# A graph attention kernel on eight cores: column factor in the values, one bound per chunk, and the order of the front rearranged

### Which function is being tuned?

```python
def _L0_gnn_ref(x, adj_a, adj_b, W_sa, a_sa, W_gcnb, b_gcnb, Wa, ba, Wb, bb):
    type_sum_a = adj_a @ x
    type_sum_b = adj_b @ x
    attn_a = jax.nn.sigmoid(jnp.concatenate([type_sum_a, x], axis=1) @ Wa.T + ba)
    attn_b = jax.nn.sigmoid(jnp.concatenate([type_sum_b, x], axis=1) @ Wb.T + bb)
    h = x @ W_sa
    Hd = h.shape[1]
    s_left = h @ a_sa[0, :Hd]
    s_right = h @ a_sa[0, Hd:]
    scores = s_left[:, None] + s_right[None, :]
    e = jnp.where(adj_a != 0, jnp.exp(-jax.nn.leaky_relu(scores, 0.01)), 0.0)
    attn = e / (jnp.sum(e, axis=1, keepdims=True) + 1e-05)
    x_a = attn @ h
    x_b = adj_b @ (x @ W_gcnb) + b_gcnb
    return jax.nn.sigmoid(attn_a * x_a + attn_b * x_b)

def _L1_gnn_ref(x, adj, weight, bias, node_w, edge_w):
    node_att = jax.nn.softmax(x @ node_w, axis=0)
    h = x @ edge_w
    e = h @ h.T
    e = jnp.where(adj > 0, e, NEG_BIG)
    edge_att = jax.nn.softmax(e, axis=1)
    combined_att = node_att * edge_att
    support = x @ weight
    output = adj * combined_att @ support
    return output + bias
h = jnp.maximum(_layernorm(x, axis=-1), 0.0)      # x: 3327 x 256, adj: 3327 x 3327, zeros and ones
x = x + _L0_gnn_ref(h, adj, adj, ...)
h = jnp.maximum(_layernorm(x, axis=-1), 0.0)
x = x + _L1_gnn_ref(h, adj, ...)
```

### Which lines change?

The column factor (`kgcol`, now `ghat`) is taken out of the bound, whose limit is then one constant, and multiplied into the values. So a bound covers 2 tiles, or a whole chunk where nothing is to be interleaved. Y and the small columns are projected together and V apart; V is kept in 32 bits over the former x tiles and scaled and split in one pass, while TensorE forms strip 0's neighbourhood sums. The exponentials of chunks 0 and 1 begin in the projections. The second layer's masks come by 13 pairs of small DMAs and are scaled in place in strips 7 to 11, and strip 0 is read one chunk earlier.

```diff
-LN_K = 6.931471805599453
+TOP, LN_K = 65536.0, 11.090354888959125
+FINE = 63.0
-GROUPS = [(SA, 256), (GC, 256), (SM, 6), (WT, 256), (ED, 256), (ND, 1)]
+GROUPS = [(GC, 256), (SM, 6), (SA, 256), (WT, 256), (ED, 256), (ND, 1)]
-    X_PARTS = [(0, 4), (4, 10), (10, 16), (16, 26)]
+    X_PARTS = [(0, 4), (4, 10), (10, 16), (16, 22), (22, 26)]
...
+        SOON = CHUNKS[1][1] + 1
+        SOON_COLS = 8
+        EXP_AT = {9: (0, 0, 3), 10: (0, 3, 6), 11: (1, 6, 9), 12: (1, 9, 11)}
+        MASK_LOAD_AT = {2 * CPS + 2 * n: n for n in range(T // 2)}
+        MASK_AT = {k: n for n, k in enumerate([k for k in range(7 * CPS, NK) if k % CPS < 3][:T // 2])}
-        FIRST_OUT = {CPS * (s + 1) + 3: s for s in range(NS - 1)}
-        SECOND_OUT = {CPS * (s + 1) + 4: s for s in range(NS - 1)}
+        FIRST_OUT = {CPS * (s + 1) + 3 - (s == 0): s for s in range(NS - 1)}
+        SECOND_OUT = {CPS * (s + 1) + 4 - (s == 0): s for s in range(NS - 1)}
... GpSimd
+                if k in MASK_LOAD_AT:
+                    a = 2 * MASK_LOAD_AT[k]
+                    for n in range(UT):
+                        w = min(SW, OWN - n * SW)
+                        pool.dma_start(mask1[:, a:a + 2, n * SW:n * SW + w], strips[n, :, a:a + 2, 0:w]).then_inc(mask1_loaded, 16)
... ScalarE
-            def vy_high(m):
-                nc.scalar.activation(yv[:, m, 0:2, 0:D], acc[m % 4][:, :].rearrange("p (q d) -> p q d", q=2), ACT.Copy, scale=V_SCALE).then_inc(vy_hi, 1)
+            def y_high(p):
+                nc.scalar.activation(yv[:, 2 * p:2 * p + 2, Y_HI, 0:D], y_banks(p)[:, :, 0:D], ACT.Copy, scale=V_SCALE).then_inc(y_hi, 1)
+                nc.scalar.activation(smraw[:, 2 * p:2 * p + 2, :], y_banks(p)[:, :, D:D + 6], ACT.Copy, scale=V_SCALE).then_inc(y_hi, 1)
+            def v_keep(p):
+                nc.scalar.activation(xall[:, 2 * p:2 * p + 2, :], v_bank(p), ACT.Copy, scale=V_SCALE).then_inc(v_raw, 1)
+            def v_high(t):
+                nc.scalar.activation(yv[:, t, V_HI, 0:D], xall[:, t, :], ACT.Copy, scale=ghat[:, t:t + 1]).then_inc(v_hi, 1)
             def split_high(k):
-                act.wait_ge(mask_ok, e_count(k))
+                act.wait_ge(mask_ok, k + 1)
-                nc.scalar.activation(x_ring[:, k % XR, 0, 0:z - a], w_ring[:, k % WR, 0:z - a], ACT.Copy, scale=KEEP).then_inc(part_hi, 1)
+                nc.scalar.activation(x_ring[:, k % XR, 0, 0:z - a], w_ring[:, k % WR, 0:z - a], ACT.Copy, scale=1.0 / (FINE + 1.0)).then_inc(part_hi, 1)
... VectorE
             def split_low(k):
-                v.tensor_tensor(x_ring[:, k % XR, 1, 0:z - a], w_ring[:, k % WR, 0:z - a], x_ring[:, k % XR, 0, 0:z - a],
-                                ALU.subtract).then_inc(part_lo, 1)
+                v.scalar_tensor_tensor(out=x_ring[:, k % XR, 1, 0:z - a], in0=x_ring[:, k % XR, 0, 0:z - a], scalar=-FINE,
+                                       in1=w_ring[:, k % WR, 0:z - a], op0=ALU.mult, op1=ALU.add).then_inc(part_lo, 1)
+            def v_low(t):
+                v.scalar_tensor_tensor(out=yv[:, t, V_CROSS, 0:D], in0=xall[:, t, :], scalar=gb[:, t:t + 1],
+                                       in1=yv[:, t, V_HI, 0:D], op0=ALU.mult, op1=ALU.subtract).then_inc(v_lo, 1)
-            def bound(k, between=iter(())):
-                for j in range(a, z):
-                    vec.wait_ge(exp_ok, s * T + j + 1)
-                    w = w_ring[:, k % WR, j - a, :]
-                    v.scalar_tensor_tensor(out=w, in0=w, scalar=kgcol[:, j:j + 1], in1=a_ring[:, k % AR, j - a, :],
-                                           op0=ALU.min, op1=ALU.mult).then_inc(mask_ok, 1)
-                    next(between, None)
-                if k < OWN_CHUNKS:
-                    v.tensor_scalar(mask1[:, a:z, s * SW:s * SW + w], a_ring[:, k % AR, 0:z - a, 0:w], MASKED, -MASKED, ALU.mult, ALU.add).then_inc(mask1_ok, 1)
+            def bound(k, between):
+                width = z - a if between is None else 2
+                for b in range(a, z, width):
+                    c = min(b + width, z)
+                    vec.wait_ge(exp_ok, s * T + c)
+                    w = w_ring[:, k % WR, b - a:c - a]
+                    ins = v.scalar_tensor_tensor(out=w, in0=w, scalar=TOP, in1=a_ring[:, k % AR, b - a:c - a],
+                                                 op0=ALU.min, op1=ALU.mult)
+                    if c == z:
+                        ins.then_inc(mask_ok, 1)
+                    if between is not None:
+                        next(between, None)
...
-            for k in range(2, NK + 5):
-                if k - 2 < NK:
-                    split_low(k - 2)
-                if k < NK:
-                    bound(k, ending)
+            for k in range(NK + 5):
+                if k == 2:
+                    split_low(0)
+                    split_low(1)
+                elif 4 <= k < NK + 2:
+                    split_low(k - 2)
+                    next(ending, None)
+                if 2 <= k < NK:
+                    bound(k, ending if live else None)
+                if k in V_AT:                      # k = 0: all 26 tiles of V
+                    for t in V_AT[k]:
+                        v_low(t)
+                if k in MASK_AT:
+                    m = mask1[:, 2 * MASK_AT[k]:2 * MASK_AT[k] + 2, :]
+                    v.tensor_scalar(m, m, MASKED, -MASKED, ALU.mult, ALU.add).then_inc(mask1_ok, 1)
... TensorE
-                for m in V_BESIDE[p]:
-                    project(m)
-                for t in range(2 * p, 2 * p + 2):
-                    small(t)
+                project_y(p)
+                project_v(p)
...
-            for m in range(V_SOON[1] + 1, T):
-                if m == V_SOON[2]:
-                    pe.wait_ge(ycols_ok, 1)
-                    near(0, 0)
-                project(m)
-            for k in range(1, CPS):
-                near(k, 0)
+            for u in range(UT):
+                for k in range(CPS):
+                    near(k, u)
+            pe.wait_ge(vcols_ok, 2)
             for k in range(CPS):
-                near(k, 1)
-                if k == 0:
-                    pe.wait_ge(g_lo, 1)
+                pe.wait_ge(v_lo, CHUNKS[k][1])
                 for u in range(UT):
                     attended(k, u)
```

More of the change, by code:

```diff
@@ L93, in build @@
         mv = sb("mv", [P, UT, 2])
-        smt = sb("smt", [P, T, 6])
+        smt, smraw = sb("smt", [P, T, 6]), sb("smraw", [P, T, 6])
         rab = sb("rab", [P, T, 2])
-        bcol, kgcol, eps_col, nodes = (sb(n, [P, T]) for n in ("bcol", "kgcol", "eps_col", "nodes"))
+        bcol, ghat, eps_col, nodes = (sb(n, [P, T]) for n in ("bcol", "ghat", "eps_col", "nodes"))
+        gb = nodes
         half_sm, inv_sa = sb("half_sm", [P, 1]), sb("inv_sa", [P, 1])
@@ L164, in build @@
         h_saved_rows = nc.dram_tensor("h_rows", [T, P, 2, D], F16, kind="Internal").ap()
-        acc = [ctx.enter_context(nc.psum_tensor(f"acc{b}", [P, 512], F32)) for b in range(6)]
+        wide = ctx.enter_context(nc.psum_tensor("acc", [P, 4 * 512], F32))
+        acc = [wide[:, b * 512:(b + 1) * 512] for b in range(4)] + [
+            ctx.enter_context(nc.psum_tensor(f"acc{b}", [P, 512], F32)) for b in range(4, 6)]
         tr = [ctx.enter_context(nc.psum_tensor(f"turn{b}", [P, 512], F32)) for b in range(2)]
@@ L191, in build @@
         q_mm, q_hi, q_lo = sem("q_mm"), sem("q_hi"), sem("q_lo")
-        mask1_ok, rows_loaded, rows_ones = (sem(n) for n in ("mask1_ok", "rows_loaded", "rows_ones"))
+        mask1_ok, mask1_loaded, rows_loaded, rows_ones = (sem(n) for n in ("mask1_ok", "mask1_loaded", "rows_loaded", "rows_ones"))
         sc_mm, mx_ok = sem("sc_mm"), sem("mx_ok")
@@ L214, in bank_w, with y_banks, v_bank @@
             return acc[2 * ((i + 2) % 3) + 1]
-        def e_count(k):
-            s, a, z = chunk(k)
-            return s * T + z
+        def y_banks(p):
+            return wide[:, (p % 2) * 1024:(p % 2 + 1) * 1024].rearrange("p (u c) -> p u c", u=UT)
+        def v_bank(p):
+            return acc[4 + p % 2][:, :].rearrange("p (u d) -> p u d", u=UT)
         def split_product(psum, parts_l, parts_r):
@@ L240, in build, with under, group_tiles @@
         PAIRS = T // 2
[L241 to L247, removed]
-        FIRST_OUT = {CPS * (s + 1) + 3: s for s in range(NS - 1)}
-        SECOND_OUT = {CPS * (s + 1) + 4: s for s in range(NS - 1)}
-        OWN_CHUNKS = -(-OWN // SW) * CPS
+        LATE_HIGH = (5, 6, 7)
+        V_AT = {0: range(0, T)}
+        def under(first, size):
+            return -(-(first + size - v_at) // (D * 4)) if first + size > v_at else 0
+        V_UNDER_W = [under(r * W_BYTES, W_BYTES) for r in range(WR)]
+        V_UNDER_X = [min(T, under(WR * W_BYTES + r * X_BYTES, X_BYTES)) for r in range(XR)]
+        S_GROUPS = -(-(T - UT) // 4)
+        SOON = CHUNKS[1][1] + 1
+        SOON_COLS = 8
+        EXP_AT = {9: (0, 0, 3), 10: (0, 3, 6), 11: (1, 6, 9), 12: (1, 9, 11)}
```

(170 more changed lines are left out.)

184 lines of the change are left out of this document (75 added, 109 removed).

### What did one profiled run look like?

The page is one execution under the profiler, slowest core; times in us unless marked ns, Lnnn a source line. Parts: engine busy times, 40 slices in busy tenths (PEclk is TensorE's granted clock), DMA queues, the critical chain, the costliest instruction groups (busy, mean ns, idle before and its releaser), DMA issues.

```text
span 468.9 us, 10630 instructions; the slowest of 8 cores (464.8 to 468.9 us)
## 1 busy us (share of the span) xinstructions
PE 441.8 (94%) x4083; PEld 368.6 (79%) x4083; DVE 426.2 (91%) x1101; ACT 345.4 (74%) x661; POOL 54.3 (12%) x105
## 2 busy tenths in 40 slices
PE   8597999987999999999999999999999999999697
PEld 8544665876888888888888888888888888898475
DVE  1789979999999999999999999999999997577984
ACT  1234659885998989797979797979798953647780
POOL 1135400100202010101010101010101000000000
PEclk9989999998999999999999999999999999999799
DMA  7917400461546474647474646565565211910001
GB/s 179 276 33 104 91 3 0 57 92 22 86 87 96 76 117 77 104 64 130 63 129 64 127 66 116 78 107 84 104 90 102 30 47 43 249 47 1 2 1 36
DMA packets 31442, 38.47 MB, mean 82 GB/s; under 512 B 1920, under 2 KB 22304, under 8 KB 31392
## 3 DMA queue, kind: packets, MB, share of 16 engines
q0 software_dynamic: 9360, 22.16, 31.8%
q1 hardware_dynamic: 21264, 14.69, 11.1%
q10 hardware_dynamic: 768, 0.95, 0.9%
HBM read 56.11 MB, written 3.83 MB: 128 GB/s over the span
## 4 chain that ended last, share of the span: by engine, by line
DVE 46%; ACT 23%; PE 20%; issue 6%; DMA 3%; SPq 0%; ACTq 0%; DVEq 0%
DVE work L808 14%; DVE work L690 10%; ACT work L422 9%; ACT work L430 7%; PE acc L226 5%; DMA work<-in_x 3%; PE acc L1296 3%; PE acc L1172 3%; PE acc L1184 2%; DVE mix L847 2%; ACT hrow L368 2%; DVE yv L955 2%; ACT ht L377 2%; DVE hparts L684 1%; DVE stats L871 1%
## 5 line engine op out<-in xcount | busy, mean ns | idle before, releaser
L1172 PE MATMUL acc<-yv,work 128*128 128x258 f16 x1352 | 171.9, 274 | 6.2 <-DVE mix L847 6.2
L1184 PE MATMUL acc<-yv,work 128*128 128x257 f16 x1352 | 169.8, 273 | 1.5 <-DVE work L690 1.4
L808 DVE SCALAR_TENSOR_TENSOR work<-work,kgcol 128x256 f32<-128x256 f32 x338 | 156.2, 472 | 0.0
L1172 PEld LDWEIGHTS acc<-yv,work 128*128 128x128 f16 x1352 | 130.7, 97 | 27.3 <-DVE mix L847 8.3
L1184 PEld LDWEIGHTS acc<-yv,work 128*128 128x128 f16 x1352 | 131.1, 97 | 20.4 <-DVE work L690 2.3
L422 ACT ACTIVATE work<-work,bcol 128x256 f32<-128x256 f32 x338 | 141.7, 501 | 4.4 <-DVE work L690 3.9
L690 DVE TENSOR_TENSOR work<-work 128x1280 f16<-128x1280 f32 (+1 forms) x65 | 99.5, 1531 | 1.4 <-ACT work L430 1.4
L430 ACT ACTIVATE work<-work 128x1280 f16<-128x1280 f32 (+1 forms) x65 | 84.9, 1307 | 17.1 <-DVE work L808 17.1
L317 POOL DMA_DIRECT2D work<-in_strips x65 | 34.9, 537 | 267.4 <-PE acc L1184 144.0
L226 PE MATMUL acc<-whi,ht 128*128 128x512 f16 (+3 forms) x224 | 41.9, 278 | 7.0 <-DVE wlo L714 3.2
L226 PEld LDWEIGHTS acc<-whi,ht 128*128 128x128 f16 (+1 forms) x224 | 17.4, 98 | 21.8 <-DVE ht L678 4.0
(11 more groups left out here) (157 smaller groups left out, 514.5 us busy)
## 6 DMA issues: line engine op xcount, KB each, us to landing
work<-in_strips POOLq DMA_DIRECT2D x52, 320.0 KB, 5.5
work<-in_strips POOLq DMA_DIRECT2D x13, 384.0 KB, 4.6
xin<-in_x SPq DMA_DIRECT2D x13, 256.0 KB, 6.2
work<-h_rows SPq DMA_DIRECT2D x2, 1536.0 KB, 11.6
h_rows<-hparts SPq DMA_DIRECT2D x13, 128.0 KB, 2.0
work<-in_x SPq DMA_DIRECT2D x2, 768.0 KB, 16.4
work<-in_x SPq DMA_DIRECT2D x1, 1280.0 KB, 18.2
h_rows<-whi SPq DMA_DIRECT2D x7, 128.0 KB, 2.0
```

Of the source, the lines that this page charges most:

```text
L808: v.scalar_tensor_tensor(out=w, in0=w, scalar=kgcol[:, j:j + 1], in1=a_ring[:, k % AR, j - a, :], op0=ALU.min, op1=ALU.mult).then_inc(mask ...
L1172: nc.tensor.matmul(bank_a(i)[:, 0:D + 2], a_ring[:, k % AR, j - a, c], yv[:, j, (Y_HI, Y_LO)[q], :], start=(j == 0 and q == 0), stop=(j == ...
L1184: mm = nc.tensor.matmul(bank_w(i)[:, 0:D + 1], x_ring[:, k % XR, q, j - a, c], yv[:, j, (V_HI, V_CROSS)[q], 0:D + 1], start=(j == 0 and q ...
```

### How long did it take before?

| | before |
|---|---|
| time, median of 3 | 470.75 us (470.58 to 471.07) |
| profiled execution | 470.71 us |
| its span, slowest core | 468.9 us |
| granted TensorE clock, mean of each core | 0.982 to 0.989 |
| PE / DVE / ACT busy | 94% / 91% / 74% |
| chain that ended last, by engine | DVE 46%, ACT 23%, PE 20% |
| HBM read / written | 56.11 MB / 3.83 MB |

### Did it help?

Change in run time: -1.7%.

The changed kernel takes 462.55 us (median of 4 runs, 461.80 to 462.71) against 470.91 us before on the same chips. It is 8.4 us faster; 457.5 us were forecast, 13 us less than before. The comparison of the runs puts the ratio at 0.9831, with a 95% interval of 0.9811 to 0.9851 (the two medians alone give 0.9822); the ratios given with the experiments are of the same kind. Three runs in which half of the cores ran long at a lower clock (507.45 us of the kernel before, 492.53 and 504.55 us of the last experiment) are left out of all times here.

The account below looks back on a forecast made before the run. VectorE was taken to pace the strips at 24.0 us each, then TensorE at 23.0 to 23.2. 470.75 less 8.5 (strips) and 4.5 (front) gave 457.7 us; predicted 457.5, between 450 and 467.

Parts of the forecast that it names:

- VectorE paces the strips, and TensorE takes over: In the strips: VectorE sets the pace at 24.0 us a strip; after merging TensorE bounds at 23.0 to 23.2 us.
- Merging bounds frees VectorE, 1.4 us a strip: In the strips: chunks of five go from 1.98 to 1.72 us, of six from 2.37 to 1.98, 1.4 us less per strip.
- TensorE needs 22.8 us a strip, 23.0 to 23.2 with losses: In the strips: 208 products and 8 turns at 2.4 GHz need 22.8 us; fewer bounds to hide behind make it 23.0 to 23.2.
- The masks "give most of that back" in strips 7 to 10: 13 in-place masks on VectorE, at least 0.40 us each, three per strip, return most of the merging's gain there.
- Eight strips gain about 1 us and four some 0.2 us: Sum over the strips after merging and masks: 8 to 9 us gained.
- The front brings 3 to 5 us: Before the strips' pace: moved masks and strip 0 read a chunk earlier remove most of TensorE's 5 us wait for its first mix.
- the danger that the forecast named: In the front: V's pass delays strip 0's exponentials, TensorE idles some 10 us more, about 474 us; slower by over 0.2%: 0.10.
- The tail stays: The tail of the kernel: no change in its time.

Follow-up runs that it names:

- the last experiment: The changed kernel with one bound per tile in the strips and the limit read from a column holding 65536 for every tile: 473.5 us.

### Why was the prediction right in its direction and too large in its size?

**The main cause.** In each strip (256 rows) VectorE runs 26 bounds, one for each tile: a `scalar_tensor_tensor` that takes the minimum with a limit and multiplies by the adjacency. Before, VectorE needed 24.17 us a strip and TensorE 23.43 us. Taking the column factor out of the bound turned its limit from a [128, 1] column into a constant, and that alone shortens a bound of 256 elements from 472 to 417 ns, in the trace from one start to the next from 0.40 to 0.34 us. With 26 bounds a strip this frees some 1.6 us, VectorE drops behind TensorE, and the strip stops at TensorE's 23.43 us. The kernel before with this one operand replaced took 461.88 us, the whole change 462.55 us, the kernel before 470.9 us. The reverse holds as well: with one bound per tile and the limit read from a column the changed kernel took 473.5 us, with the constant 462.59 us.

**VectorE paces the strips, and TensorE takes over.** Right, but not for all strips. The chain of waits that ended last went from 46% VectorE and 20% TensorE to 79% TensorE. In the kernel before, VectorE was full throughout, but TensorE first had finished chunks in stock: the low half of a strip's third chunk was done 6 to 8 us before TensorE took it in strips 1 to 5 (counted from 0), and 5.6 us before from strip 6 to strip 12. Between 120 and 250 us TensorE waited once for VectorE, for 0.4 us, and up to 237 us it needed 23.4 to 23.5 us a strip, but for one strip of 26.1 us, which holds that wait and 2.1 us of other products. Only from 237 us on did the strips take 24.17 us, with one wait in each for VectorE's last instruction on a strip's bank (`mix`). Measured at the 8 short matmuls ("turns") that TensorE does once in each strip from the third on, the changed kernel is 3.1 us ahead at the first (137.1 against 140.2 us), gains 0.6 us in the next four strips, and 4.4 us in the six after them.

**Merging bounds frees VectorE, 1.4 us a strip.** The freed time was undersized and its main source was missed. The forecast took 0.66 us for a pair and left a single bound at 0.40 us; measured from start to start are 0.60 and 0.34 us, which frees 2.3 us a strip, 1.6 us of it by the constant and 0.7 us by the merging. Only 0.74 us a strip were needed to hand the pace to TensorE. With one bound per tile again the changed kernel took 462.59 us, so the merging is worth nothing beside the constant: in the kernel before with the constant alone VectorE is busy for 77.0 to 77.7 of 80 us. I priced the new bound by size only and took its old form as given; the operand that the diff changes was the dearer part. That price stood in the trace of before, where the same operation on the same shape ran with a constant (0.5) in one line and with a column (`tg`) in another:

```profile
L868 DVE SCALAR_TENSOR_TENSOR xin<-mix,xin 128x256 f32<-128x256 f32 x26 | 10.7, 410 | 0.0
L841 DVE SCALAR_TENSOR_TENSOR mix<-mix,tg 128x256 f32<-128x256 f32 x26 | 12.3, 474 | 0.1
```

Pairs that still read a column were not run. By the 0.66 us of the forecast, which is also the measured 0.60 us and the column's 0.06 us, they would free an estimated 1.4 us a strip, enough to hand over the pace without the constant.

**TensorE needs 22.8 us a strip, 23.0 to 23.2 with losses.** This is the term of the strips that was mis-sized. I divided columns by 2.4 GHz, which gives 107 ns for 257 columns; the chain shows 1.10 us for ten of them, 110 ns, and 1.11 us for ten of 258 columns, at a granted clock of 1.00. 208 products and the turns are 23.43 us. The number stood in the trace of before, in the last strip, where VectorE had nothing more to do:

```profile
390.00 1.10 PE acc L1184 x10
391.11 1.11 PE acc L1172 x10
```

The Trainium skill ("TensorE: Matmul & The Clock Gate", section "Wait — 56ns, not 53.3ns?") has columns divided by the clock plus a fixed 2.5 ns or so per matmul, which by it would be an estimated 109.6 ns for 257 columns; the 110 ns here agree within a nanosecond. So VectorE's pace cost 0.74 us a strip and not the 1.2 us of slack that were forecast.

**The masks "give most of that back" in strips 7 to 10.** Wrong here. The 13 scalings of the second layer's masks take 0.37 us each. Without them the time was 462.12 us, no different, since they fall into VectorE's slack, as long as TensorE sets the pace. Their price as such was only somewhat high: with the limit read from a column, where VectorE paces the strips again, three masks made a strip 25.03 us long instead of 24.16 us, 0.29 us each against the 0.40 us forecast.

**Eight strips gain about 1 us and four some 0.2 us.** The sum of 8 to 9 us was too large, and that it came no further from the truth is partly luck: the gain fell on other strips. The four strips from the first turn to 237 us gained 0.6 us in all, where some 4 us were forecast, and the six after them, the four with three masks each included, 0.74 us each. From the first turn on it is 5.1 us.

**The front brings 3 to 5 us.** Right in size, wrong as a gain that only the new front brings. At the first turn the changed kernel is 3.1 us ahead. The kernel before with the constant alone is 3.6 us ahead there, since the faster bounds relieve VectorE, which had been full from 80 us on. And the changed kernel with the column and one bound per tile is still 2.3 us ahead, but loses it again in the strips, where VectorE sets the pace. So each of the two brings some 2 to 4 us, and they do not add up: the rearranged front adds nothing to the constant (462.55 against 461.88 us). The pass over the values V, which scales them by the column factor and splits them in 26 pieces, took ScalarE 10.4 us, where 10.5 were forecast, but from 70.3 us on and not from 66. The attended products started at 82 us and not at 80, and strip 0 ended at 101 us, forecast 98, before 99.5. ScalarE is busy without a gap from 80 to 105 us, and TensorE, which waited 4.2 us for VectorE in the front before, waits 6.3 us for the results' halves there; with the pass in 13 pairs and without the factor the kernel took 458.49 us. So the danger that the forecast named, V's pass holding up the exponentials, was real, though it came to some 2 us of waits and not to 10. The effect of reading strip 0 a chunk earlier was not run alone.

**The tail stays.** Right, to 0.1 us.

In sum the forecast had the strips at 8.5 and the front at 4.5 us; measured are 5.1 and 3.1 us, and the one operand alone brings both.

### What carries over to other kernels?

Look at what kind of operand an instruction loses, not only at how many elements or instructions: a per-partition column as a scalar had a price of its own, 0.06 us per instruction. Before pricing a merge, look for the same operation with a constant in the trace, and test the operand alone. And take the other engine's floor from a stretch of the same trace in which it runs unhindered, since the gain ends there: here the next microsecond of VectorE's time was worth nothing in the strips, while a shorter pass over V on ScalarE and VectorE was worth 4 us in the front. Two engines that are both full need not both set the pace: count an engine's output stretch by stretch, since work in stock can hide the other's pace, here for the first half of the strips.

### What did the runs show of the hardware?

A `scalar_tensor_tensor` on VectorE of 128x256 in 32 bits, with a 16-bit second input, took 407 to 417 ns with a constant as its scalar, in six kernels, and 472 and 486 ns with a [128, 1] column, in two. Between kernels that differ in this operand alone the difference was 55 ns (472 against 417) and 69 ns (486 against 417); from one start to the next it was about 60 ns in both. It was there also where all values of the column were equal, and at 1280 elements it was 60 ns too (1549 against 1489 ns).

Matmuls of 257 and 258 columns in 16 bits took 110.5 ns on average from one start to the next at a granted clock of 1.00.
